# Row normalisations behind the high halves between two passes, five tiles summed on chip, and a later feature tail, in a one-core transformer layer

## The edit

1. **ACT between the passes.** `high_x` no longer calls a row normalisation in pass 1. Of the four that it called there, tile 4's now stands behind the high half of tile 0, tile 5's behind the last weight piece, and those of tiles 6 and 7 in `opening`, behind the high halves of tiles 4 and 5. The `acc` normalisations of tiles 2 and 3 stand behind the high halves of tiles 0 and 2 (before: 0 and 1), in both passes. **POOL there:** the gathers of tiles 5, 6 and 7 are issued ahead of the writes of tiles 1, 2 and 3.
2. **The end.** Behind the second `set_acc`, which comes early in pass 1, POOL gathers the rows of the last five tiles once more from `out_x`, into the five ring buffers, which are free by then (`res_of`). At the end DVE adds a tile's normalised `acc` to them (`sum_rows`), and POOL writes the sums plainly, without accumulating (`put_rows`), two tiles behind. Tiles 0 to 2 are written as before.
3. **The feature tail.** `tail_at` gives token tile 1 one step instead of two; each later step runs half a tile later, and the last one beside tile 4.
4. **Buffers.** The rope tables `cs` now lie behind stage buffers 0 to 3, and stage buffers 8 and 9 behind those, so that x buffers 0 and 1 lie on stage buffers 0 to 3, x buffers 2 and 3 on the rope tables, and the router row on stage buffers 8 and 9. The loads of x rows 2 and 3 wait for the last rope in place of four feature stores.

```diff
@@ attention phase: buffers, tail, loads
-            stage = [sb(f"stage{b}", [P, TOK_BLOCK]) for b in range(STAGES)]
+            stage = [None] * STAGES
+            for b in range(4):
+                stage[b] = sb(f"stage{b}", [P, TOK_BLOCK])
+            cs = [sb(f"cs{b}", [P, 2, TOK_BLOCK]) for b in range(2)]
+            for b in (8, 9, 4, 5, 6, 7):
+                stage[b] = sb(f"stage{b}", [P, TOK_BLOCK])
...
-            cs = [sb(f"cs{b}", [P, 2, TOK_BLOCK]) for b in range(2)]
...
         def tail_at(t):
-            return range(ALL + 2 * t, min(ALL + 2 * t + 2, ALL + TAIL))
+            first, last = (ALL + 2 * t, ALL + 2 * t + 2) if t == 0 else (ALL + 2, ALL + 3) if t == 1 else (ALL + 2 * t - 1, ALL + 2 * t + 1)
+            return range(first, min(last, ALL + TAIL))
...
             def load_x(t):
-                if t < XR:
+                if t < 2:
                     for b in (2 * t, 2 * t + 1):
                         stored(UNITS - 1 - (UNITS - 1 - b) % STAGES)
+                elif t < XR:
+                    sp.wait_ge(roped, QK)
...
             def load_router():
-                for b in (2 * XR, 2 * XR + 1):
+                for b in (8, 9):
@@ feed-forward phase: POOL
+        def res_of(i):
+            return rows[i - (TT - RING)][:]
...
-            for i in FIRST:
-                scale_y(i)
-                if i:
-                    add_rows(i - 1, i - 1)
+            scale_y(0)
+            scale_y(1)
+            add_rows(0, 0)
+            scale_y(2)
             gather_x(TT + RING)
-            add_rows(TILES - 1, TILES - 1)
-            for u in range(RING + 1, TT):
-                gather_x(TT + u)
+            scale_y(3)
+            gather_x(TT + RING + 1)
+            add_rows(1, 1)
+            gather_x(TT + RING + 2)
+            add_rows(2, 2)
+            add_rows(3, 3)
...
             set_acc(1)
+            pool.wait_ge(turned, PASSES * TT)
+            for i in range(TT - RING, TT):
+                gather(res_of(i), TT * (PASSES - 1) + i, res_in)
+            def put_rows(i):
+                e = TT * (PASSES - 1) + i
+                if i < TT - RING:
+                    add_rows(e, i)
+                else:
+                    pool.wait_ge(summed, i - (TT - RING) + 1)
+                    pool.indirect_dma_start(out=out, out_offset=bass.IndirectOffsetOnAxis(ap=chosen[:, e:e + 1], axis=0),
+                                            in_=res_of(i), in_offset=None).then_inc(scattered, 16)
             for i in range(TT):
                 scale_y(TT + i)
-                if i:
-                    add_rows(TT + i - 1, i - 1)
-            add_rows(PASSES * TT - 1, TT - 1)
+                if 0 < i <= TT - RING:
+                    put_rows(i - 1)
+                elif i > TT - RING + 1:
+                    put_rows(i - 2)
+            for i in range(TT - 2, TT):
+                put_rows(i)
@@ feed-forward phase: DVE
+            def sum_rows(i):
+                dve.wait_ge(y_normed, TT * (PASSES - 1) + i + 1)
+                dve.wait_ge(res_in, 16 * RING)
+                nc.vector.tensor_tensor(res_of(i), res_of(i), acc[:, i, :], ALU.add).then_inc(summed, 1)
...
                         measure_y(hf, TILES + i)
+                        sum_rows(TILES + i - 1)
...
+                else:
+                    sum_rows(TT - 1)
@@ feed-forward phase: ACT
             def high_x(x, i):
...
-                look = RING - 1 if x else LOOK
-                if i + look < TT:
-                    normalise_x(TT * x + i + look)
+                if x == 0 and i + LOOK < TT:
+                    normalise_x(i + LOOK)
@@ opening
                 for i in SECOND:
                     high_x(hf, i)
+                    if hf and i + 2 < TT:
+                        normalise_x(TT * hf + i + 2)
@@ closing
                     if more:
                         high_x(hf + 1, i)
-                    if i + 2 < TILES:
-                        normalise_y(TT * hf + i + 2, i + 2)
+                    if more and i == 0:
+                        normalise_x(TT * (hf + 1) + TILES)
+                    if i in (0, 2):
+                        normalise_y(TT * hf + 2 + i // 2, 2 + i // 2)
                 if more:
                     high_piece(*other)
+                    normalise_x(TT * (hf + 1) + TILES + 1)
```

More of the change, by code:

```diff
@@ L339, in attention_phase @@
         hot_b = sb("hot_b", [P, SURE_TILES, P], F32R)
+        router_sb = lambda n, s, d=F32: sb("r_" + n, s, d)
+        sure_route = Router(nc, router_sb, router_sems, SURE_TILES, sure, sure, 1, hot_b, dict.fromkeys(Router.SEMAPHORES, 0))
         raw_scores = sb("raw_scores", [P, tiles])
@@ L348, in attention_phase @@
         y_var, y_rstd, y_shift = y_small[:, 0:1], y_small[:, 1:2], y_small[:, 2:3]
-        router_sb = lambda n, s, d=F32: sb("r_" + n, s, d)
-        sure_route = Router(nc, router_sb, router_sems, SURE_TILES, sure, sure, 1, hot_b, dict.fromkeys(Router.SEMAPHORES, 0))
         att_ps = [ps(f"att_ps{r}", [P, 4 * P]) for r in range(2)]
@@ L1370, in ffn_phase @@
         scattered = sem("scattered")
+        res_in = sem("res_in")
+        summed = sem("summed")
         w1_v = w1.rearrange("(h k p) (c f) -> c h p k f", h=2, p=P, f=CHUNK)
```

## The computation

```python
x = hidden_states                                   # (1, 4096, 1024)
x = x + layernorm(attention(layernorm(x)))          # 16 heads, 8 for k and v
x = x + layernorm(ffn(layernorm(x)))

def attention(x):                                   # Wq, Wk, Wv, Wo with biases
    q, k, v = rope(heads(x @ Wq.T + bq)), rope(heads(x @ Wk.T + bk)), heads(x @ Wv.T + bv)
    qp, kp = features(q), features(k)               # sin, cos of x / max(|x|, 1e-6) @ R.T
    kv  = einsum('bhsf,bhsd->bsfd', kp, v)          # for each row, summed over its heads
    return einsum('bhsf,bsfd->bhsd', qp, kv).reshape(b, s, 1024) @ Wo.T + bo

def ffn(x):
    idx = top_k(x @ w_r + b_r, 2048)                # the rows that are kept
    y = gelu(x[idx] @ w1 + b1) @ w2 + b2            # 1024 -> 4096 -> 1024
    return zeros_like(x).at[idx].set(y)             # the other rows: 0, and layernorm(0) is 0
```

## Where the time went without the edit

| | |
|---|---|
| runs | median 2901.27 us of 3 (2899.89 to 2904.7) |
| profiled execution | 2903.08 us, its span 2901.3 us |
| mean granted clock of PE in it | 0.982 of full speed |
| busy in the span | PE 2785.6 us, PE's weight loads 2185.1, DVE 1695.3, ACT 844.1, POOL 443.7 |

### Profiler output for the unedited kernel

One profiled execution on the slowest core, in us unless ns is written; L12 is line 12 of the kernel. 1 busy time (PEld: TensorE's weight loads), 2 busy tenths in 40 slices (PEclk: granted clock), 3 DMA queues, 4 the chain that ended last, 5 costly groups with the idle time before them and its releaser, 6 DMA issues.

```text
span 2901.3 us, 41429 instructions
## 1 busy us (share of the span) xinstructions
PE 2785.6 (96%) x15924; PEld 2185.1 (75%) x15924; DVE 1695.3 (58%) x2502; ACT 844.1 (29%) x1114; POOL 443.7 (15%) x490
## 2 busy tenths in 40 slices
PE   7999999999999899999699999999979999999997
PEld 6777777666666688887578878888867888888885
DVE  6787877777777666679444444444454444444444
ACT  3333334334335332332322212121133212212212
POOL 0222222111211333333400010000021000000002
PEclk9999999999999899999799999999989999999998
DMA  6566534454546777674421121111143111111113
GB/s 222 183 218 228 203 125 151 131 162 153 175 155 181 205 181 190 166 170 114 152 79 51 51 73 52 51 51 43 51 116 95 51 44 51 51 43 51 51 44 58
DMA packets 224709, 335.07 MB, mean 115 GB/s; under 512 B 51569, under 2 KB 117745, under 8 KB 224561
## 3 DMA queue, kind: packets, MB, share of 16 engines
q1 hardware_dynamic: 212144, 298.42, 34.5%
q0 software_dynamic: 7232, 25.19, 3.4%
q10 hardware_dynamic: 5184, 9.44, 1.0%
HBM read 240.28 MB, written 92.70 MB: 115 GB/s over the span
## 4 chain that ended last, share of the span: by engine, by line
issue 24%; PE 23%; DMA 2%; POOL 1%; ACT 1%; DVE 1%; SPq 0%; ACTq 0%; POOLq 0%; DVEq 0%
PE f_h_ps L1808 12%; PE f_o_ps L1830 11%; DMA f_raw<-in_w 1%; POOL out_x L1486 1%; DMA f_rows<-out_x,chosen 1%; DVE f_w_lo L1547 0%; ACT f_w_hi L1668 0%; POOL f_rstd L1468 0%; ACT f_act_out L1677 0%; PE f_h_ps L1769 0%; DVE f_acc L1559 0%; ACT f_acc L1655 0%; ACT f_acc L1650 0%; ACT f_h_hi L1680 0%; POOL f_shift L1470 0%
## 5 line engine op out<-in xcount | busy, mean ns | idle before, releaser
L1559 DVE TENSOR_TENSOR f_acc<-f_o_ps,f_acc 128x512 f32<-128x512 f32 x512 | 345.5, 688 | 230.3 <-PE f_o_ps L1830 229.6
L1830 PE MATMUL f_o_ps<-f_w_hi,f_h_hi 128*128 128x512 f32 x1024 | 400.9, 391 | 12.0 <-DVE f_acc L1559 10.4
L1808 PE MATMUL f_h_ps<-f_xt_hi,f_w_hi 128*128 128x512 f32 x1024 | 401.7, 392 | 3.7 <-DVE f_xt_lo L1565 3.7
L1830 PE MATMUL f_o_ps<-f_w_hi,f_h_lo 128*128 128x512 f32 x1024 | 400.1, 391 | 0.0
L1830 PE MATMUL f_o_ps<-f_w_lo,f_h_hi 128*128 128x512 f32 x1024 | 400.0, 391 | 0.0
L1808 PE MATMUL f_h_ps<-f_xt_lo,f_w_hi 128*128 128x512 f32 x1024 | 399.1, 390 | 0.0
L1808 PE MATMUL f_h_ps<-f_xt_hi,f_w_lo 128*128 128x512 f32 x1024 | 399.0, 390 | 0.0
L1668 ACT ACTIVATE f_w_hi<-f_raw 128x1024 fp32r<-128x1024 f32 x128 | 135.3, 1057 | 882.6 <-DMA f_raw<-in_w 882.4
L819 DVE SCALAR_TENSOR_TENSOR p_stacked<-p_mm,p_bias,p_cs 64x512 f32<-64x512 f32 x384 | 287.8, 749 | 137.1 <-ACT p_squares L1014 86.8
L1547 DVE TENSOR_TENSOR f_w_lo<-f_raw,f_w_hi 128x1024 fp32r<-128x1024 f32 x128 | 156.3, 1221 | 336.8 <-ACT f_w_hi L1668 336.8
L724 POOL TENSOR_TENSOR p_stage<-p_stage,p_spread 128x512 f32<-128x512 f32 x128 | 168.8, 1324 | 506.2 <-DMA p_spread<-norm_scratch 500.8
(11 more groups left out here) (242 smaller groups left out, 4498.8 us busy)
## 6 DMA issues: line engine op xcount, KB each, us to landing
f_raw<-in_w SPq DMA_DIRECT2D x128, 512.0 KB, 3.6
p_spread<-norm_scratch SPq DMA_DIRECT2D x256, 128.0 KB, 3.8
feat_scratch<-p_stage SPq DMA_DIRECT2D x128, 256.0 KB, 3.0
p_xt<-in_x SPq DMA_DIRECT2D x32, 512.0 KB, 4.0
m_kraw<-feat_scratch SPq DMA_DIRECT2D x32, 512.0 KB, 8.0
m_qf<-feat_scratch SPq DMA_DIRECT2D x32, 512.0 KB, 5.5
m_xr<-in_x SPq DMA_DIRECT2D x32, 512.0 KB, 7.8
out_x<-m_xr SPq DMA_DIRECT2D x32, 512.0 KB, 4.5
```

The source lines that it names most:

```text
L1559: nc.vector.tensor_tensor(acc[at], o_ps[j % O_BANKS][:], acc[at], ALU.add).then_inc(added, 1)
L1808: last = nc.tensor.matmul(h_ps[b][f][:], a, w, start=(k == 0 and t == 0), stop=(k == KT - 1 and t == 2))
L1830: last = nc.tensor.matmul(o_ps[j % O_BANKS][:], a, b, start=(f == 0 and t == 0), stop=(f == FT - 1 and t == 2))
```

## Expected

PE, busy for 96% of the span, was taken as the bound, so only its waits and the two ends could be gained. 17.4 + 1.3 - 2.7 = 16.0 us less gave 2885 us on the median, bounds 2880 to 2894.

## Timing with the edit

Run time stayed within half a per cent, down by 0.49%.

The changed kernel takes 2887.11 us (median of 5, 2882.8 to 2889.5) against 2899.89 for the kernel before in the same comparison (5 runs, 2897.49 to 2904.7). The ratio is 0.9951, with a 95% interval of 0.994 to 0.9962: 11 to 17 us less. The forecast was 2885 us, 16 less.

What follows compares the result with a forecast made beforehand.

Steps and rivals of the forecast that it cites:

- The hand-over (part 1): Between the passes: PE's 15.3 us wait for f_xt_lo and 2.1 us of slow clock go, 17.4 us gained.
- Rival A: Pass 1's first product: a new PE wait replaces the one removed, half the gain (8.7) lost, 2894 us; chance 0.12.
- Rival C: Between the passes: the wait stays because tile 3's low half is late for another reason, 2903 us; chance 0.04.
- Rival B: Early pass 1: the extra gathers stop PE's weight loads; three stopped loads lose 26 us, giving 2911; chance 0.03.
- The end (part 3): Last rows: sums on DVE and plain writes move the end from 2901.3 to 2904.0, 2.7 us lost.
- The chain up to the last write: At the end: sums, statistics, POOL's operations and issue put the last write's start at about 2893.8, before at 2889.48.
- POOL's small operation beside a sum: At the end: POOL's 128x1 add takes 1.31 us beside a DVE sum against 0.23; sign: 1.2 or more.
- the issue beside a sum: At the end: POOL's indirect write issue takes 1.56 us during a DVE sum against 1.02 otherwise.
- the landing: At the end: the last plain write lands after 5.5 us, with 4.1 and 7.1 as the ends.
- From there PE alone sets the pace. 1.3 us gained: Attention's hand-over: PE takes the mask at 1001.8, before at 1003.06, and keeps the 1.3 us gained.
- The first wait: Attention's hand-over: of the two waits replacing the old two for m_att, one of about 8 us.
- Rival D: Feed-forward part: PE's 6.6 us wait for f_acc goes too, 6.6 and 2.1 us more gained, 2877 us; chance 0.06.

Runs made afterwards that it cites:

- e4: Kernel before with only ACT's new order between the passes, POOL's order as it was: 2882.99 us, ratio 0.9947 to before.
- e5: Kernel before with only POOL's new order, gathers of tiles 5 to 7 ahead of the writes: 2883.94 us, ratio 0.9943 to before.
- e2: Kernel before with only the five extra gathers, the sums on DVE and the plain writes: 2902.11 us, ratio 1.0008 to before.
- e7: Changed kernel with POOL's residual of a tile ahead of the feature scaling beside it: 2876.17 us, ratio 0.991 to before.
- e8: Changed kernel with three of pass 0's second four accumulating writes and the extra gathers held behind later weight pieces: 2880.04 us, ratio 0.9931 to before.
- e6: Changed kernel with one sum and one plain write, for the last tile alone, in place of five: 2882.5 us, ratio 0.9939 to before.
- e10: Changed kernel with one sum, residual ahead of feature scaling, paced writes and the old feature tail: 2869.04 us, ratio 0.9887 to before.

## Review

### Why the prediction came out as it did

**The hand-over (part 1) was right in size and mechanism, with one edit too many.** Forecast 17.4, measured 17.7, 15.3 of it the wait. The clock in the stretch is 1.00 where it was 0.89. One reading was wrong without touching the sum: behind the wait of 9.50 us on ACT the prediction saw two more of about 8, and the trace has one, of 8.21 before 2166.49; the next normalisation, at 2168.59, waits for nothing. The text took the gathers ahead of the writes for a part of what is needed; e4 and e5 show that ACT's order or POOL's alone is enough. Rival A, a new wait inside the first product, lost for a reason the prediction gave only as slack: even with the old order of gathers, 3.54 us of lateness on ACT arrive at PE as 0.3. Rival C, another cause for a late low half, is out with the wait itself.

**The extra gathers (part 2) cost nothing**, as taken: e2's pass 1 differs from that of before by 0.3 us. Rival B is out.

**The end (part 3) had the right sign, and one term was mis-sized.** The chain up to the last write was forecast to make it 4.3 us later and did so by 4.4. The wait of 0.8 came as 0.79. POOL's small operation beside a sum was taken at 1.31 and took 1.08, under the 1.2 that was named as a sign, and the issue beside a sum was taken at 1.56 and took 1.83; these two misses nearly cancel. What missed is the landing: 5.5 us was taken, with 4.1 as the lower end, from gathers; the plain write landed after 3.4. From there to the last instruction it took 5.1 us where 4.7 was kept. So 2.7 lost became 1.0.

The Trainium skill, "SBUF — State Buffer", section "Who interferes with whom", infers that descriptor generation is not held up by a tensor_tensor. The row at 2872.27 decides as the one of the earlier trace rows did: 1.83 us of issue beside such an operation, 0.95 without.

**The feature tail (part 4) failed.** The step in question is "From there PE alone sets the pace. 1.3 us gained". By the moment of the trace its places came out: forecast were the second residual at 990.3, the mask at 999.8 and PE at 1001.8; the trace has 989.7, 999.0 and 1001.0. What the step left out is what a wait does behind its end. In the changed kernel PE stood for 2.93 us just before 1001.00, and works at the lower clock level behind it; before, the last wait had ended at 986.78 and the clock was up again. The changed kernel's PE:

```profile
1001.00 1.99 PE L1235 MATMUL m_ctx_ps<-m_att,m_vg 64*64 64x64 f32 x64 [2.93 <-DVE m_att L888]
...
1017.35 0.86 PE L1235 MATMUL m_ctx_ps<-m_att,m_vg 64*64 64x64 f32 x43
```

and its two windows behind 1000 us (the sixth number behind the stretch and its length is PEclk):

```profile
1000.00:1005.00 5.00, 4.00 (x69) 3.50 (x70) 3.48 (x7) 4.07 (x4) 2.37 (x1) 0.53 0.86 225
1005.00:1010.00 5.00, 5.00 (x18) 3.99 (x18) 2.67 (x5) 0.00 (x0) 1.88 (x2) 0.79 0.97 263
```

against these of the kernel before, in the same stretches, ahead of them its last wait and the second context product behind it:

```profile
986.78 1.99 PE L1228 MATMUL m_ctx_ps<-m_att,m_vg 64*64 64x64 f32 x64 [6.30 <-DVE m_att L881]
...
1016.66 1.16 PE L1228 MATMUL m_ctx_ps<-m_att,m_vg 64*64 64x64 f32 x64
...
1000.00:1005.00 5.00, 5.00 (x82) 3.98 (x81) 2.82 (x5) 3.97 (x5) 2.40 (x1) 1.00 0.67 155
1005.00:1010.00 5.00, 5.00 (x30) 3.86 (x32) 3.94 (x8) 0.38 (x1) 1.88 (x2) 1.00 0.85 220
```

PE took up the context product at 1001.00, 2.06 us ahead of the 1003.06 of the earlier trace rows, and the next one at 1017.35, 0.69 behind the kernel before (1016.66): 2.75 us given back in one tile (16.35 us from one to the next in place of 13.60). The prediction had priced just this for the 15.3 us wait, and not for the wait that its own part 4 made. It also compared two kernels at one moment of the trace; the changed one had begun this part 1.9 us earlier (945.1 against 947.0). Counted from there, PE took up the product after 55.9 us in place of 56.0: of the forecast 1.3 there was only 0.1. The first wait came to 11.2 us in place of the forecast 8; what makes it that much longer, no run separates. That the waits hang on what part 4 named, the residual behind the scaling, e7 shows: it takes the scaling from ahead of the residual, and 8.8 us go.

**Rival D**, the wait for f_acc, was right not to be the forecast: it stayed at 6.5. Its cause and price hold: e8 takes the writes out of the load's way and gains 8.2 where 6.6 and 2.1 were put down.

In sum 0.3 us of the miss lie in the hand-over, 1.7 in the end and 3.6 in attention. The first two are in the change's favour and the last against it, so that -14.4 lies as near to -16.0 as it does is in part luck.

### What to carry to other kernels

When two engines wait for each other in turn through a queue of transfers, look for the ring, and cut it at one place; a second cut buys nothing. Price each wait that a change makes or moves with the slow clock behind it, and compare two traces by stretches between marks, not by the moment. Where a transfer that PE needs is issued beside a train of bulky ones that nobody needs yet, let the train wait for it.

### What the runs showed of the hardware

- At the end of the program an accumulating indirect write of 128 rows took 6.1 to 7.1 us to land (before, changed, e6), a plain one 3.4, or 4.2 when it was issued beside a sum and 4.7 behind an accumulating one (e6). The last of four accumulating ones in a row beside a weight load took 11.1 (issued at 2176.14 in the changed kernel). The Trainium skill, "DMA: Bandwidth & Descriptors", section "Rules for kernel authors", says that an accumulate reads its destination and writes it later; the durations fit that, though no run here separates it from other causes.
- A weight load of 512 KB beside four accumulating writes was ready 9.7 us after DVE had freed its buffer (2175.75 to 2185.41), and 3.7 us after that with three of them held back (2175.13 to 2178.81).
- A PE wait of only 2.93 us, ending at 1001.00, was followed by a granted clock of 0.53 from 1000 to 1005, and one of 2.06 us in e6, ending at 1000.38, by 0.66 from 1000 to 1005. Behind waits of 0.53 us in e8 and of 0.56 and 1.35 us in e10 the clock stayed at 1.00.
